# The order of two transfers on the DMA queue: the stack of the last head group and the next transposed x

## What was changed

On the DMA queue the two reads of stack 3 are issued in front of the load of the next image's transposed x, and so the wait for the last scores of group 0 also stands in front of that load. Nothing else differs.

```diff
@@ -371,9 +371,9 @@
                 max_rows(b, 1)
                 if f is not None:
                     store_out(f, 1)
+                stack(b, 3)
                 if not last:
                     load_xt(b + 1, f)
-                stack(b, 3)
                 max_rows(b, 2)
                 max_rows(b, 3)
                 if not last:
```

## The computation

```python
q = jnp.einsum('bsd,de->bse', x, wq)   # 16 heads of 16; k and v in the same way
q, k = _rope(q, THETA), _rope(k, THETA)
scores = jnp.where(causal, jnp.einsum('hbqd,hbkd->hbqk', q, k) * scale, -jnp.inf)
o = jnp.einsum('hbqk,hbkd->hbqd', jax.nn.softmax(scores, axis=-1), v)
x = _layernorm(x + o.transpose(1, 2, 0, 3).reshape(b, s, D_V) @ wo)
h = jnp.concatenate([x, -x], axis=-1)
h = jax.nn.relu(s0 * _conn_dense(k0, h)) * 2
h = jax.nn.relu(s1 * _conn_dense(k1, h)) * 2
x = _layernorm(x + s2 * _conn_dense(k2, h))
```

## The kernel as it stood

| what | value |
|---|---|
| median of three runs | 1916.28 us (1914.23 to 1919.36) |
| the profiled execution | 1914.83 us, span 1913.0 us |
| TensorE busy | 1799.3 us (94%) |
| VectorE busy | 1402.9 us (73%) |
| ScalarE busy | 834.0 us (44%) |
| GpSimd busy | 357.4 us (19%) |
| mean granted clock of TensorE | 0.978 |
| share of the chain that ended last: PE | 69% |
| share of the chain that ended last: DMA k_st<-scratch | 4% |
| q_st<-scratch, 32 issues of 768 KB | 7.6 us to landing (median) |
| k_st<-scratch, 32 issues of 768 KB | 8.5 us to landing (median) |
| region<-in_xt, 8 issues of 1024 KB | 6.4 us to landing (median) |

### Its profile

One profiled execution on the slowest core, in us unless ns is written; L12 is line 12 of the kernel. 1 busy time (PEld: TensorE's weight loads), 2 busy tenths in 40 slices (PEclk: granted clock), 3 DMA queues, 4 the chain that ended last, 5 costly groups with the idle time before them and its releaser, 6 DMA issues.

```text
span 1913.0 us, 45829 instructions
## 1 busy us (share of the span) xinstructions
PE 1799.3 (94%) x19137; PEld 952.0 (50%) x19137; DVE 1402.9 (73%) x4350; ACT 834.0 (44%) x980; POOL 357.4 (19%) x358
## 2 busy tenths in 40 slices
PE   5599999999999999999999999999999999999898
PEld 2244545545554455545455454554555445554454
DVE  4677589765988669874898658977599866988334
ACT  0356431674227632375225643157422773237521
POOL 4211220221202311122211122012120231202100
PEclk9589999999999999999999999999999999999999
DMA  6610622206402144023422052320631214401000
GB/s 193 167 58 4 148 54 64 69 5 153 100 13 69 36 121 100 13 69 84 105 71 71 9 132 58 77 68 4 155 85 28 69 36 121 100 13 47 2 1 23
DMA packets 63327, 133.63 MB, mean 70 GB/s; under 512 B 10897, under 2 KB 30097, under 8 KB 56977
## 3 DMA queue, kind: packets, MB, share of 16 engines
q1 hardware_dynamic: 63120, 130.71, 27.0%
HBM read 71.17 MB, written 58.72 MB: 68 GB/s over the span
## 4 chain that ended last, share of the span: by engine, by line
PE 69%; DVE 11%; issue 6%; ACT 5%; DMA 5%; POOL 3%; SPq 1%; POOLq 0%; DVEq 0%; ACTq 0%
PE psum L507 20%; PE psum L477 18%; PE psum L579 9%; PE psum L466 6%; PE psum L493 5%; ACT region L756 4%; DMA k_st<-scratch 4%; PE psum L431 3%; DVE mx L1007 3%; PE psum L408 3%; PE psum L397 3%; PE psum L676 2%; DVE mx L1003 2%; DVE dump L1011 1%; POOL rstd L841 1%
## 5 line engine op out<-in xcount | busy, mean ns | idle before, releaser
L756 ACT ACTIVATE region<-psum 128x1024 f32<-128x1024 f32 x576 | 557.3, 1026 | 275.9 <-PE psum L507 275.3
L1007 DVE TENSOR_REDUCE mx<-psum 128x1 f32<-128x512 f32 (+2 forms) x1120 | 574.2, 525 | 102.6 <-PE psum L507 95.6
L477 PE MATMUL psum<-region,w 128*128 128x512 f16 x2048 | 519.9, 378 | 0.0
L507 PE MATMUL psum<-k_st,q_st 96*32 96x512 bf16 (+7 forms) x3768 | 457.1, 333 | 48.1 <-DMA k_st<-scratch 24.8
L749 ACT ACTIVATE region<-psum 128x512 f16<-128x512 f32 x256 | 152.8, 597 | 556.9 <-PE psum L477 445.1
L507 PE MATMUL psum<-q_st,k_st 99*32 99x512 bf16 (+4 forms) x5976 | 326.6, 328 | 20.2 <-ACT region L756 11.2
L579 PE MATMUL psum<-region,v_all 128*32 128x256 f32 (+3 forms) x4096 | 320.4, 408 | 4.1 <-POOL region L850 2.1
L850 POOL TENSOR_SCALAR_AFFINE_SELECT region<-region 128x512 f32<-128x512 f32 x256 | 169.4, 680 | 750.4 <-ACT region L756 749.9
L477 PEld LDWEIGHTS psum<-region,w 128*128 128x128 f16 x2048 | 195.1, 97 | 213.3
L507 PEld LDWEIGHTS psum<-k_st,q_st 96*32 96x32 bf16 (+1 forms) x3768 | 151.9, 96 | 282.0 <-DVE mx L1011 56.9
L1011 DVE CUSTOM_DVE_ANT_0 dump<-psum,tri_sb 128x128 bf16<-128x128 f32 x896 | 235.3, 281 | 0.0
(11 more groups left out here) (76 smaller groups left out, 1247.4 us busy)
## 6 DMA issues: line engine op xcount, KB each, us to landing
scratch<-parts SPq DMA_DIRECT2D x64, 384.0 KB, 4.4
q_st<-scratch SPq DMA_DIRECT2D x32, 768.0 KB, 7.6
k_st<-scratch SPq DMA_DIRECT2D x32, 768.0 KB, 8.5
scratch<-parts SPq DMA_DIRECT2D x64, 256.0 KB, 4.5
region<-in_xt SPq DMA_DIRECT2D x8, 1024.0 KB, 6.4
x_res<-in_x SPq DMA_DIRECT2D x8, 1024.0 KB, 9.1
scratch<-parts SPq DMA_DIRECT2D x64, 128.0 KB, 4.3
out<-y SPq DMA_DIRECT2D x16, 512.0 KB, 3.1
```

Of the source, the lines that this page charges most:

```text
L477: mm = pe.matmul(psum[:, q, :], w1[:, c, o * P:(o + 1) * P], a[:, c, :], start=(c == 0 and i == 0), stop=(c == 7 and i == 1), skip_group_c ...
L507: mm = pe.matmul(psum[i:i + columns[0], bank, col:col + n], weights[..., at + i:at + i + columns[0]], moving, start=start, stop=stop, skip ...
L756: act.activation(probs[:, U % RING, 2 * h:2 * h + 2, :], psum[:, 2 * h:2 * h + 2, :], ACT.Exp, scale=SCALE).then_inc(exp_done, 1)
L1007: op = dve.tensor_reduce(mx[:, g % 2, j, t, a // BANK:a // BANK + 1], psum[:, bank, col:col + wide], AX.X, ALU.max)
```

## Expected

TensorE was taken to bound the kernel where the change acts. Nearly all of its 14.0 us stack wait goes, less about 2 us: 1916.3 - 12 = 1904.3 us, between 1900 and 1910.5; faster by over 0.3% 0.86.

## Measured

About level: a run takes 0.35% less time than it did.

The kernel with the change takes 1907.85 us (median of 13 runs, 1901.92 to 1912.08), the kernel before beside it 1914.64 us (median of 13, 1908.79 to 1919.36). The ratio is 0.9965, with a 95% interval of 0.9953 to 0.9978: faster by 0.35%, about 6.8 us, where 12 us had been forecast. The two profiled executions have spans of 1913.0 and 1905.9 us, 7.1 us apart.

What follows compares the result with a forecast made beforehand.

Steps and rivals of the forecast that it cites:

- the whole 14.0 us: TensorE's six waits for the last head group's stack, 200 to 1840 us; nearly all of their 14.0 us should go.
- late landings and for gaps that other engines fill: About 2 us taken off the gain for stack landings staying a little late and gaps other engines fill.
- That a wait here is paid one for one: TensorE's stack waits in the attention stage lie on the path that sets the end; nearly all 14.0 us should go.
- That the stack would land as in the last image, 8.3 us after its issue,: Every k_st lands after 8.3 us instead of 10.5, 2.2 us sooner, against a 2.1 us wait.
- That no other wait of TensorE would take the place of this one: In the attention stage, the sum held no term for a new TensorE wait replacing the stack's 14.0 us.
- That the load of x may come later at no cost: The next x's load lands a few us later; its reader comes some 40 us behind, so it costs nothing.
- The strongest way to the other side,: Load issued 0.5 us behind shares DMA engines; k_st about 0.5 us later in seven images, 1920 us; no separate chance.

## Review

### Why the prediction was right, and why only about half of the forecast gain came

**The main cause.** TensorE bounds the attention stage, and in six images it stood still for the stack of the last head group, 14.0 us in all, because that stack queued behind a 1 MB load of the next x. With the stack in front, that wait measured 5.1 us, 0.8 of them in the last image. This is the gain: 8.9 us less of wait, of which 4.3 us came back as gaps in TensorE's own supply of instructions, and 2.1 us less of busy time, all by the two traces, whose spans are 7.1 us apart; the kernel went from 1914.64 to 1907.85 us. The time lay in the range, the direction was right, and the size was 6.8 us instead of 12. The forecast had taken the whole 14.0 us off and put 2 us back for late landings and for gaps that other engines fill; the two items that came were 5.1 us of wait that stayed and 4.3 us of new gaps.

**That a wait here is paid one for one** was right. With one more megabyte in front of the stack the wait rose from 14.0 to 35.3 us and the kernel from 1915.73 to 1940.33 us: 21.3 us of wait, 24.6 us of time.

**That the stack would land as in the last image, 8.3 us after its issue,** was mis-sized, and this is the first step that failed. It landed after 8.9 to 10.5 us in the six images, median 9.05, where about 8.4 us were needed. There are two reasons. First, the load of x issued 0.5 us behind the stack delays it: with that load issued 20 us later the landing came sooner in each of the six images, the median was 8.45 us, the wait 1.1 us and the time 1901.23 us (ratio to the kernel before 0.9923, interval 0.9908 to 0.9938, apart from the change's 0.9965, interval 0.9953 to 0.9978). Second, the landing scatters. In the last image, with no load of x in any kernel, 8.3 us was near the usual value (8.2, 8.3 and 8.6 us in three other kernels), but with the change it was 9.2 us there, and TensorE waited 0.8 us. A forecast that hangs on 0.1 us of margin needs the scatter of the landing, and one row does not show it.

The Trainium skill, "DMA: Bandwidth & Descriptors", section "Queues, rings and completion order", says that each DMA engine consumes the descriptors (the pieces that a transfer is cut into) of a ring in order, but that a later one may finish its write before an earlier one. The traces agree with the first half: the order of issue decided most of the landing (10.9 us median behind the load, 9.05 in front of it), and in both kernels the load and the two halves of the stack landed in the order of their issue in all six images. No whole transfer overtook an earlier one there. The order is not all, as the 8.45 us with the load away show.

**That no other wait of TensorE would take the place of this one** was the second step that failed; the sum had no term for it. TensorE's idle time put down to "issue", to nothing that the profile shows it waiting for, grew from 1.9 to 6.2 us. Such a gap ended each time 1.3 to 1.6 us after a 16 KB read of instructions was done. In the third image that read came 11.8 us after the one before it, and the gap was 2.9 us. When the stack was made to read a quarter of its bytes, with the load of x late, the reads came every 6.9 us there, the gaps were gone (5.3 us with the whole stack and the load late), and the kernel took 1890.25 us. So the stack's own transfers hold up TensorE's instructions. By which step of the read they do it is not shown. Before the change, TensorE mostly stood waiting for k_st while this happened and used up no instructions, so one wait hid the other. That is the reading that fits the numbers: with 1 MB more in front of the stack the data wait was 35.3 us and only 0.3 us of issue were left. Shortening the data wait uncovered the instruction wait.

The Trainium skill, "Runtime: NRT & Kernel Launch", section "Instruction fetch mechanics", says that instructions come in blocks of 16 KiB over a DMA queue of the sequencer's own, while the current block runs, and that the cost of crossing to the next one is mostly hidden. The traces agree on the size of the blocks. That the cost is hidden holds for most blocks here and not for those read while the stack was being moved: there the gaps of up to 2.9 us stand against it.

**The clock** was left out of the sum, and it gave something. Before, three of the six waits were followed by a granted clock of 0.50. One of them, behind a wait of 3.2 us that ended at 1054.9 us (us, TensorE busy, granted clock, DMA share, GB/s):

```profile
1054.60:1061.30 6.70, 6.42 (x68) 0.50 0.01 2
1062.00:1068.80 6.80, 6.45 (x125) 1.00 0.04 8
```

Half as many matmuls fit in such a stretch. The price is read from whole images with 2330 matmuls each, one without such a stretch and one with it:

```profile
813.92:1040.54 226.62, 219.84 (x2330) 1.00 0.28 71
1040.54:1270.92 230.38, 222.74 (x2330) 0.99 0.28 70
```

That is 2.9 us of busy time. With the change only one of the six places showed a low clock, and TensorE's busy time fell by 4.4 us in these six images. Over the run it fell by only 2.1 us, mostly because of the last image (167.0 us busy at a granted clock of 0.97 before, 168.8 us at 0.96 after), which has no load of x. A low clock does not follow each wait: waits of 1.7 to 2.9 us came with and without it, waits of 5.2 to 6.4 us always with it (six of six).

**That the load of x may come later at no cost** was right: no wait for it appears, neither with the change nor with the load another 20 us later.

**The strongest way to the other side,** that the load would share the engines with the stack and make it land 0.5 us later than before, to 1920 us, did not come: in each of the six images the stack landed sooner than before. That the load still delays the stack was real: it cost about 0.6 us of landing (9.05 against 8.45). In time this was no small part, since the kernel with the load 20 us later took 1901.23 us, 6.6 us less than with the change (ratios to the kernel before 0.9923 and 0.9965), about as much as the change itself gained.

**What stays open.** Two extra megabytes from DRAM to DRAM, moved 20 us later, gave instruction gaps of only 0.46 and 0.23 us and no measurable time (1900.61 against 1901.23 us). They too made a read of instructions come late, 8.8 to 11.0 us after the one before it against 6.7 to 8.1 us for the same reads without them, but TensorE mostly did not run dry. Whether the shape of the stack's transfers, their direction or the place in the program makes this difference was not settled. How much of the change's 4.3 us of new gaps belongs to the load of x behind the stack is not settled either, since the gaps were still 5.3 us with that load moved away.

### What to carry to other kernels

In a queue that is served in the order of issue, put the transfer that the bounding engine waits for in front of those that are needed much later, and keep the big ones away until it has landed, not just behind it: that was worth 6.8 us for the order alone and 14.5 us with the distance. Before forecasting that a wait goes to zero, compare the margin with the scatter of several landings, and ask which other supply of the same engine, its instructions among them, the wait was hiding. A wait of TensorE can cost more than its length when the clock falls in it or behind it.

### What the runs showed of the hardware that was not expected

- TensorE can run out of instructions while bulk transfers land. Gaps of 0.2 to 2.9 us, each ended 1.3 to 1.6 us after a 16 KB instruction read that had started 8.6 to 12.0 us after the one before it; with 2 x 192 KB instead of 2 x 768 KB, and reads 6.9 us apart, none.
- A wait of 3.2 us was followed by 6.7 us at a granted clock of 0.50, and this cost 2.9 us of busy time in that image. With 1 MB more in front of the stack, with six waits of 5.2 to 6.4 us, part of the low stretch passed while TensorE still stood idle, and an image had 221.4 to 222.3 us of busy time, 1.6 to 2.4 us more than the 219.8 us of an image at full clock.
